# Moving the y1 and feature loads of a two-layer graph kernel from ScalarE's queue to SyncE's, and evicting each block product in one piece

## The chip, the cores and the metric

The kernel runs on one core of a Trainium2 chip. A core has TensorE (matrix products; PE in the profile, its weight loads PEld), VectorE (DVE), ScalarE (ACT), GpSimd (POOL) and SyncE (SP), each with an instruction stream of its own that runs strictly in order, and sixteen DMA engines. SP and ScalarE both issue DMAs here, each on a queue of its own (q1 and q10). Engines wait for each other through semaphores: an instruction that waits holds up all that stands behind it on its engine, DMA issues included. The metric is the device time of one execution in microseconds (us).

## What is computed

Two graph layers on 1250 nodes with 1024 features, over 41250 edges (src, dst), with a normalised input and a residual:

```python
def _sage_sum(h, src, dst, Ws, Wn, b):
    h_neigh = jax.ops.segment_sum(h[src], dst, num_segments=N_NODES)
    return h @ Ws + h_neigh @ Wn + b
...
h = jnp.maximum(_layernorm(x, axis=-1), 0.0)
h = _sage_sum(h, src, dst, Ws1, Wn1, b1)
h = _sage_sum(h, src, dst, Ws2, Wn2, b2)
return x + h
```

## The kernel before

Neighbour sums are products with a matrix AT of edge counts (1250 by 1250), and they commute with the weights, so y = h Wn is formed first and AT y is the neighbour part. Every fp32 operand is split in a high half (a rounding copy, made by ScalarE) and a low half (the rest, made by VectorE or GpSimd), and each product is three matmuls, or two with AT.

**Stage one** (to 170 us): y1 = h Wn1 in 20 tiles (two halves of the columns by ten node tiles; tiles 0 to 7 come first, then 8 and 9 in turns, and so on), with the counting of edges between them. ScalarE copies a finished tile from PSUM into one of two buffers y1_out (`save_y1`) and issues its store to y1_dram. SP meanwhile loads "windows" of edges, eight small DMAs for each of ten groups, and eight slabs of Wn1 for the second half (`sync_order`). GpSimd, VectorE and ScalarE turn windows and slabs into operands in the same order.

**Stage two** (172 to 372 us): eight feature tiles j, each 72 matmuls of the weights W_st(j) with h (L1155) and 60 of y_st(j), a column block of y1, with AT (L1163). W_st and y_st have one buffer each. So W_st(j+1) can be loaded once the 72 matmuls are done (semaphore wst_used) and y_st(j+1) once the 60 are (h1_done). ScalarE issues both loads (L711, L720, L722), rounds them (L728, L764, L765) and copies the finished tile into h1T (`h1_save`, L770); VectorE makes the low halves (L979, L982, L984). Beside it, the second layer's weights are prepared: 40 sums of quarters of Ws2 and Wn2 (five for each of eight batches). SP loads four quarters (L474), GpSimd adds two (prep_sum, L617), ScalarE rounds the sum (`prepare_high`, L779), GpSimd makes the low half (L622), and SP stores both to sums_dram (`store_sums`, L487). There are five buffers. GpSimd does sum i, then the low half i-2. The next batch's quarters are loaded behind the store of the third sum of a batch. ScalarE takes the sums in parts (`prepared`), two parts a feature tile, 13 in all.

**Stage three** (from 372.7 us): the second layer by seven block products for each of two matrices, as in Strassen's scheme: 14 products (`SEQUENCE`) of four steps k, each step five tiles of three matmuls (L1192). Left operands are blocks of h1T or GpSimd's sums of them (L650), right operands come from sums_dram or the weights. There are eight PSUM banks for five tiles a product, so the first tiles of a product must be evicted (L1009, or L798 on ScalarE) before the fourth and fifth tile of the next can begin. Before the products, SP loads b2 and x into the output s2, and VectorE adds the bias to half of it (L991). The last stage (L1208, from 563 us) adds the neighbour part.

Of the kernel before, what the change touches and what calls it, by code (L numbers as in the profile page):

```python
# [69 lines left out]
PARTS = 2 * (KF - 1) - 1  # L70
# [123 lines left out]
def sync_order():  # L194
# [3 lines left out]
    for p, event in enumerate(stage1_order()):  # L198
# [6 lines left out]
        if p in ends and ends[p] == NT - 1:  # L205
            yield ("windows", EARLY + 1)
# [26 lines left out]
def gnn_kernel(nc, x, src, dst, ws1, wn1, b1, ws2, wn2, b2, out):  # L233
# [5 lines left out]
    with ctx:  # L239
# [159 lines left out]
        def _(sp):  # L399
# [44 lines left out]

            sp.wait_ge(rows_saved, 32)
            sp.wait_ge(row_found, 1)
            for a in range(EARLY - 1):
                load_windows(a)

            def load_w_st():  # L450
                sp.dma_start(W_st_raw[:, LO, :, :], ws1[:, 0:P].rearrange("(k p) c -> p k c", p=P)).then_inc(wst_in, 16)

            for what, n in sync_order():
# [3 lines left out]
                elif what == "w_st":  # L457
                    sp.wait_ge(w_used, KF - 1 + 2)
                    load_w_st()
                else:  # L460
                    load_windows(n)
# [30 lines left out]
            load_quarters(0)  # L492
            for part in range(1, PARTS + 1):
                store_sums(part)
# [43 lines left out]
        def _(pool):  # L538
# [86 lines left out]
            pool.wait_ge(y1_done, 2 * NT)  # L625
# [30 lines left out]
        def _(act):  # L656
# [5 lines left out]
            def save_y1(i):  # L662
                (half, t), r = divmod(i, NT), rows_of(i % NT)
# [44 lines left out]

            def load_w_st(j):
                act.wait_ge(wst_used, j)  # L710
                act.dma_start(W_st_raw[:, LO, :, :],  # L711
                              ws1[:, j * P:(j + 1) * P].rearrange("(k p) c -> p k c", p=P)).then_inc(wst_in, 16)

            def load_y_st(j):
                if j:
                    act.wait_ge(h1_done, j)
                else:
                    act.wait_ge(y1_saved[0], NT * 16)
                    act.wait_ge(y1_saved[1], NT * 16)
                act.dma_start(y_st_raw[:, LO, 0:NT - 1, :],  # L720
                              y1_dram[0:(NT - 1) * P, j * P:(j + 1) * P].rearrange("(s p) c -> p s c", p=P)).then_inc(yst_in, 16)
                act.dma_start(y_st_raw[:LAST, LO, NT - 1, :],  # L722
                              y1_dram[(NT - 1) * P:N, j * P:(j + 1) * P]).then_inc(yst_in, 16)
# [516 lines left out]
```

## Time and profile before

| | |
|---|---|
| median of 3 runs | 660.21 us (660.18 to 660.24) |
| the profiled execution | 660.24 us, its span 658.4 us |
| PE busy | 637.4 us, 97% of the span |
| ACT busy | 175.7 us |
| DVE busy | 280.3 us |
| POOL busy | 212.4 us |
| DMA queues q1 (SP), q10 (ScalarE) | 76.08 MB, 13.91 MB |

Busy time is that of the engine's own instructions; issuing a DMA and waiting are not counted. Times in a timeline are microseconds from the start of the span.

### The profile page before, as it was taken

To read this page: it belongs to the slowest core of one execution; us is meant where nothing else is said; L and a number is where in the kernel's file an instruction comes from. 1 tells how busy PE (TensorE), PEld (TensorE's weight loads), DVE (VectorE), ACT (ScalarE), POOL (GpSimd) and SP (SyncE) were. 2 spreads that over 40 slices of the span, in tenths; PEclk is the share of its full clock that TensorE was granted. 3 is DMA by queue.
4 is the path that set the end of the run, shared out by engine and by line. 5 is a ranking of instruction groups with operands and counts; after the bars stand their busy time and mean duration, and the time that the engine had idled before them with its cause. 6 is when DMAs were issued, how large, how long until landed. Compare 5 with 4: busy or idle time off the path is not lost.

```text
span 658.4 us, 8500 instructions
## 1 busy us (share of the span) xinstructions
PE 637.4 (97%) x3280; PEld 555.4 (84%) x3280; DVE 280.3 (43%) x386; ACT 175.7 (27%) x292; POOL 212.4 (32%) x201
## 2 busy tenths in 40 slices
PE   3799999999899999999999999999999999999997
PEld 2688778887799999999999988888888888887885
DVE  2653799783111211120122383325287987611111
ACT  5444343222213313323233121311334433100000
POOL 5432335000247656775680157103214013000000
PEclk9899999999999999999999999999999999999999
DMA  8622330001446766566755766455422243011111
GB/s 276 216 40 56 85 112 33 33 33 62 137 135 196 258 222 232 199 223 202 259 216 176 246 223 231 157 159 160 127 81 69 76 160 96 33 54 59 61 48 62
DMA packets 62724, 90.61 MB, mean 138 GB/s; under 512 B 16545, under 2 KB 34987, under 8 KB 62678
## 3 DMA queue, kind: packets, MB, share of 16 engines
q1 hardware_dynamic: 42342, 76.08, 34.6%
q10 hardware_dynamic: 20336, 13.91, 6.8%
q8 instruction: 30, 0.49, 0.3%
q14 instruction: 16, 0.13, 0.1%
HBM read 58.49 MB, written 31.48 MB: 137 GB/s over the span
## 4 chain that ended last, share of the span: by engine, by line
PE 62%; DMA 1%; DVE 0%; ACT 0%; POOL 0%; issue 0%; SPq 0%; DVEq 0%
PE PS L1192 29%; PE PS L1208 14%; PE PS L1155 10%; PE PS L1163 9%; DMA quarters<-ws_in 1%; DVE W_st L979 0%; POOL prep_sum L617 0%; ACT W_st L728 0%; DVE s L1047 0%; ACT prep L779 0%; SPq L487 0%; DVEq L1046 0%
## 5 line engine op out<-in xcount | busy, mean ns | idle before, releaser
L1192 PE MATMUL PS<-right,left 128*128 128x512 f32 x840 | 190.6, 389 | 0.0
L1192 PEld LDWEIGHTS PS<-right,left 128*128 128x128 f32 x840 | 157.8, 188 | 32.6
L1067 PE MATMUL PS<-W,HT 128*128 128x512 f32 (+1 forms) x480 | 123.0, 406 | 2.5 <-issue 2.4
L1155 PE MATMUL PS<-HT,W_st 128*128 128x416 f32 (+1 forms) x576 | 110.4, 352 | 2.4 <-issue 1.7
L1155 PEld LDWEIGHTS PS<-HT,W_st 128*128 128x128 f32 x576 | 107.9, 188 | 4.0 <-issue 3.1
L1067 PEld LDWEIGHTS PS<-W,HT 128*128 128x128 f32 (+1 forms) x480 | 87.8, 190 | 22.0 <-issue 2.8
L1163 PE MATMUL PS<-AT,y_st 128*128 128x416 f32 (+2 forms) x480 | 92.1, 351 | 0.0
L1163 PEld LDWEIGHTS PS<-AT,y_st 128*128 128x128 f32 (+1 forms) x480 | 90.0, 188 | 0.7
L650 POOL TENSOR_TENSOR left_sum<-h1T 128x640 f32<-128x640 f32 x24 | 41.9, 1746 | 149.9 <-PE PS L1192 120.0
L617 POOL TENSOR_TENSOR prep_sum<-quarters 128x512 f32<-128x512 f32 x40 | 51.6, 1293 | 102.8 <-PE PS L1067 62.8
L1208 PE MATMUL PS<-y_high,AT 128*128 128x512 f32 (+1 forms) x200 | 78.4, 392 | 0.0
L1208 PE MATMUL PS<-y_low,AT 128*128 128x512 f32 (+1 forms) x200 | 78.4, 392 | 0.0
L622 POOL TENSOR_TENSOR prep<-prep_sum,prep 128x512 fp32r<-128x512 f32 x40 | 60.7, 1520 | 25.9 <-ACT prep L779 25.9
L979 DVE TENSOR_TENSOR W_st<-W_st_raw,W_st 128x1024 fp32r<-128x1024 f32 x8 | 14.4, 1798 | 85.2 <-ACT W_st L728 85.2
L1208 PEld LDWEIGHTS PS<-y_low,AT 128*128 128x128 f32 (+1 forms) x200 | 37.2, 186 | 8.8
L1047 DVE TENSOR_TENSOR s<-s,PS 128x512 f32<-128x512 f32 (+1 forms) x20 | 13.7, 687 | 72.0 <-PE PS L1208 72.0
L1208 PEld LDWEIGHTS PS<-y_high,AT 128*128 128x128 f32 (+1 forms) x200 | 37.1, 185 | 8.7
L982 DVE TENSOR_TENSOR y_st<-y_st_raw,y_st 128x1152 fp32r<-128x1152 f32 x8 | 10.9, 1358 | 77.7 <-ACT y_st L765 77.7
L779 ACT ACTIVATE prep<-prep_sum 128x512 fp32r<-128x512 f32 x40 | 23.6, 624 | 64.8 <-POOL prep_sum L617 35.7
L1009 DVE TENSOR_TENSOR s<-s,PS 128x512 f32<-128x512 f32 (+1 forms) x60 | 37.2, 681 | 6.5 <-PE PS L1192 4.5
L924 DVE TENSOR_TENSOR hot_n<-iota_n,pair_key 128x1600 f16<-128x1600 f16 x40 | 39.4, 985 | 0.0
L922 DVE TENSOR_TENSOR hot_m<-iota_m,pair_m 128x1280 f16<-128x1280 f16 x40 | 33.0, 826 | 9.3 <-PE PS L1059 9.2
(79 smaller groups left out, 452.1 us busy)
## 6 DMA issues: line engine op xcount, KB each, us to landing
sums_dram<-prep SPq DMA_DIRECT2D x40, 512.0 KB, 2.9
right<-sums_dram SPq DMA_DIRECT2D x40, 512.0 KB, 3.5
y_dram<-y_out ACTq DMA_DIRECT2D x18, 256.0 KB, 2.1
y_st_raw<-y_dram ACTq DMA_DIRECT2D x8, 576.0 KB
s<-x_in SPq DMA_DIRECT2D x18, 256.0 KB
out<-s SPq DMA_DIRECT2D x18, 256.0 KB
W_raw<-wn_in SPq DMA_DIRECT2D x16, 256.0 KB, 4.0
xin<-x_in SPq DMA_DIRECT2D x8, 512.0 KB, 12.2
```

The costliest lines, as they stand in the source:

```text
L617: nc.gpsimd.tensor_tensor(prep_sum[:, i % PREP, LO, :], quarters[:, QUARTERS.index(a), :], quarters[:, QUARTERS.index(b), :], op).then_inc ...
L622: nc.gpsimd.tensor_tensor(prep[:, i % PREP, LO, :], prep_sum[:, i % PREP, LO, :], prep[:, i % PREP, HI, :].bitcast(F32), ALU.subtract).the ...
L650: nc.gpsimd.tensor_tensor(left_sum[:, k, LO, :], h1_block(*a, k), h1_block(*b, k), op).then_inc(left_summed, 1)
L779: nc.scalar.activation(prep[:, i % PREP, HI, :], prep_sum[:, i % PREP, LO, :], ACT.Copy).then_inc(prep_hi, 1)
L922: nc.vector.tensor_tensor(hot_m[:, u % HOT, :, :, :], iota_m[:, :, :].unsqueeze(1).to_broadcast([P, ROW, P, 2]), pair_m[:, u, :, :].unsque ...
L924: nc.vector.tensor_tensor(hot_n[:, u % HOT, :, :, :], iota_n[:, :, :].unsqueeze(1).to_broadcast([P, ROW, NCOL, 2]), pair_key[:, u, :, :].u ...
L1009: nc.vector.tensor_tensor(c, c, PS[:r, BANKS2[g % 8], :], op).then_inc(dve_evicted, 1)
L1067: ins = nc.tensor.matmul(PS[:r, bank, :], HT[:, a, k, t * P:t * P + r], W[:, k, b, :], start=first and m == 0, stop=last and m == 2)
L1155: ins = nc.tensor.matmul(PS[:, banks[c], 0:w_], W_st[:, a, k, :], HT[:, b, k, o_:o_ + w_], start=k == 0 and m == 0, stop=False)
L1163: ins = nc.tensor.matmul(PS[:, banks[c], 0:w_], y_st[:r, part, s, :].bitcast(dt), AT[:r, s, o_:o_ + w_].bitcast(dt), start=False, stop=s = ...
L1192: ins = nc.tensor.matmul(PS[:, BANKS2[g % 8], :], left[:, k, a, i * P:(i + 1) * P], right[:, KB - 1 - k, b, :], start=k == 0 and j == 0, s ...
L1208: ins = nc.tensor.matmul(PS[:rows_of(t), BANKS2[g % 8], :], AT[:r, s, t * P:t * P + rows_of(t)].bitcast(dt), y.bitcast(dt), start=s == 0 a ...
```

## The change

Four things are done at once.

1. SP stores the y1 tiles and loads W_st and y_st. In stage one a store of y1 stands in SP's order after the windows of the group before, and later at the end of each tile. In stage two SP's loads and its stores of sums are written in one loop over j.
2. ScalarE only rounds and copies. In stage two it rounds W_st first and then the part, y_st before it copies h1T; the parts are now 14.
3. GpSimd no longer waits for the end of stage one before the first sum; the first quarters are loaded by SP after the first y_st.
4. In stage three the ten results of a product are evicted in one piece after the operands of the next product's third step, where two of five tiles used to go ahead of them.

```diff
-PARTS = 2 * (KF - 1) - 1
+PARTS = 2 * (KF - 1)
...
+            save_y1(0)
             sp.wait_ge(rows_saved, 32)
             sp.wait_ge(row_found, 1)
-            for a in range(EARLY - 1):
-                load_windows(a)
...
+            for i in range(1, EARLY):
+                load_windows(i - 1)
+                save_y1(i)
...
-            load_quarters(0)
-            for part in range(1, PARTS + 1):
-                store_sums(part)
+            for j in range(KF):
+                if j:
+                    sp.wait_ge(wst_used, j)
+                    load_w_st(j)
+                    store_sums(2 * j - 1)
+                sp.wait_ge(y1_saved[0], NT * 16)
+                sp.wait_ge(y1_saved[1], NT * 16)
+                if j:
+                    sp.wait_ge(h1_done, j)
+                sp.dma_start(y_st_raw[:, LO, 0:NT - 1, :],
+                             y1_dram[0:(NT - 1) * P, j * P:(j + 1) * P].rearrange("(s p) c -> p s c", p=P)).then_inc(yst_in, 16)
+                sp.dma_start(y_st_raw[:LAST, LO, NT - 1, :],
+                             y1_dram[(NT - 1) * P:N, j * P:(j + 1) * P]).then_inc(yst_in, 16)
+                if j:
+                    store_sums(2 * j)
+                else:
+                    load_quarters(0)
...
-            pool.wait_ge(y1_done, 2 * NT)
...
-                act.wait_ge(y1_freed, Y1_BANKS + i + 1)
-                act.dma_start(y1_dram[t * P:t * P + r, half * HALF:(half + 1) * HALF],
-                              y1_out[:r, i % 2, :]).then_inc(y1_saved[i % 2], 16)
...
             for j in range(KF - 1):
-                load_w_st(j + 1)
+                w_st_high(j + 1)
                 prepare_high(2 * j + 1)
-                w_st_high(j + 1)
-                load_y_st(j + 1)
+                y_st_high(j + 1)
                 h1_save(j, j % 2)
-                y_st_high(j + 1)
                 prepare_high(2 * j + 2)
...
-                if k == 2 and n >= KB:
-                    evict(p - 1, range(2))
...
                 if k == 2 and n >= KB:
-                    evict(p - 1, range(2, MB))
+                    evict(p - 1)
```

The last two pieces are the same on ScalarE and VectorE.

How SP's instructions stand in stage two, from the first quarters to the third feature tile. Before (sums_dram<-prep is a store of a sum, quarters a reload):

```order
191 L474 DMA quarters<-ws_in 128x512 x4
192 L487 DMA sums_dram<-prep 128x1024 x3
193 L474 DMA quarters<-ws_in 128x512 x4
194 L487 DMA sums_dram<-prep 128x1024 x5
195 L474 DMA quarters<-ws_in 128x512 x4
```

And with the change:

```order
208 L462 DMA W_st_raw<-ws_in 128x8x128
209 L501 DMA sums_dram<-prep 128x1024 x3
210 L488 DMA quarters<-ws_in 128x512 x4
211 L515 DMA y_st_raw<-y_dram 128x9x128
212 L517 DMA y_st_raw<-y_dram 98x128
213 L501 DMA sums_dram<-prep 128x1024 x3
214 L462 DMA W_st_raw<-ws_in 128x8x128
215 L501 DMA sums_dram<-prep 128x1024 x2
216 L488 DMA quarters<-ws_in 128x512 x4
217 L501 DMA sums_dram<-prep 128x1024
218 L515 DMA y_st_raw<-y_dram 128x9x128
219 L517 DMA y_st_raw<-y_dram 98x128
```

Each feature load now stands between stores of sums.

ScalarE over one feature tile. Before:

```order
106 L711 DMA W_st_raw<-ws_in 128x8x128
107 L779 ACTIVATE prep<-prep_sum 128x512 x3
108 L728 ACTIVATE W_st<-W_st_raw 128x1024
109 L720 DMA y_st_raw<-y_dram 128x9x128
110 L722 DMA y_st_raw<-y_dram 98x128
111 L770 ACTIVATE h1T<-PS,b_sb 128x416 x2
112 L770 ACTIVATE h1T<-PS,b_sb 128x418
113 L764 ACTIVATE y_st<-y_st_raw 128x1152
114 L765 ACTIVATE y_st<-y_st_raw 98x128
115 L779 ACTIVATE prep<-prep_sum 128x512 x3
```

And with the change:

```order
81 L736 ACTIVATE W_st<-W_st_raw 128x1024
82 L786 ACTIVATE prep<-prep_sum 128x512 x3
83 L772 ACTIVATE y_st<-y_st_raw 128x1152
84 L773 ACTIVATE y_st<-y_st_raw 98x128
85 L778 ACTIVATE h1T<-PS,b_sb 128x416 x2
86 L778 ACTIVATE h1T<-PS,b_sb 128x418
87 L786 ACTIVATE prep<-prep_sum 128x512 x3
```

Both DMA issues are gone from it, and the part of sums stands behind the weights.

VectorE in stage three, where product 9 is evicted beside the operands of product 10 (left and right are the low halves, s_92<-s_92,PS an eviction). Before:

```order
794 L1028 TENSOR_TENSOR left<-left_sum,left 128x640
795 L1032 TENSOR_TENSOR right<-right_sum,right 128x512
796 L1028 TENSOR_TENSOR left<-left_sum,left 128x640
797 L1032 TENSOR_TENSOR right<-right_sum,right 128x512
798 L1009 TENSOR_TENSOR s_92<-s_92,PS 128x512 x4
799 L1028 TENSOR_TENSOR left<-left_sum,left 128x640
800 L1032 TENSOR_TENSOR right<-right_sum,right 128x512
801 L1009 TENSOR_TENSOR s_92<-s_92,PS 128x512 x6
```

And with the change:

```order
783 L1029 TENSOR_TENSOR left<-left_sum,left 128x640
784 L1033 TENSOR_TENSOR right<-right_sum,right 128x512
785 L1029 TENSOR_TENSOR left<-left_sum,left 128x640
786 L1033 TENSOR_TENSOR right<-right_sum,right 128x512
787 L1029 TENSOR_TENSOR left<-left_sum,left 128x640
788 L1033 TENSOR_TENSOR right<-right_sum,right 128x512
789 L1012 TENSOR_TENSOR s_92<-s_92,PS 128x512 x10
```

The four evictions of the first two tiles moved behind the third pair of low halves.

## Rows read from the trace of the kernel before

**Rows 1.** The chain that ended last: start us, length us, what.

```profile
347.68 13.66 PE PS L1155 x72
361.34 11.38 PE PS L1163 x60
372.72 190.43 PE PS L1192 x840
```

**Rows 2.** Who waited for whom: us in total, times, longest.

```profile
PEld PS L1067 <- ACT y_out L667: 0.9, 2, 0.5
...
PE PS L1155 <- DVE W_st L979: 0.7, 1, 0.7
```

**Rows 3.** The same view of SP's own waits.

```profile
SPq L487 <- POOL prep L622: 151.7, 40, 24.0
```

**Rows 4.** W_st and y_st: ns least/median/most, first and last start; then landing.

```profile
L979 DVE TENSOR_TENSOR W_st<-W_st_raw,W_st x8: 1226/1934/2258, 168.2 to 343.0; 128x1024 fp32r<-128x1024 f32 x8
...
DMA to landing us min/median/max: 3.8/4.4/5.3
...
L982 DVE TENSOR_TENSOR y_st<-y_st_raw,y_st x8: 1357/1358/1360, 179.0 to 355.9; 128x1152 fp32r<-128x1152 f32 x8
L984 DVE TENSOR_TENSOR y_st<-y_st_raw,y_st x8: 284/1381/1386, 180.2 to 357.1; 98x128 fp32r<-98x128 f32 x8
```

**Rows 5.** DMA issues of the page: count, KB each, us to landing.

```profile
sums_dram<-prep SPq DMA_DIRECT2D x40, 512.0 KB, 2.9
```

**Rows 6.** Timeline of ScalarE: start us, length us, operation, [idle before <- releaser].

```profile
73.03 0.60 ACT L667 ACTIVATE y_out<-PS 128x512 f32<-128x512 f32 x1 [1.93 <-PE PS L1067]
...
197.37 0.37 ACTq L720 DMA_DIRECT2D y_st_raw<-y_dram  x1
...
204.22 1.17 ACT L764 ACTIVATE y_st<-y_st_raw 128x1152 fp32r<-128x1152 f32 x1 [3.50 <-DMA y_st_raw<-y_dram]
...
205.49 1.66 ACT L779 ACTIVATE prep<-prep_sum 128x512 fp32r<-128x512 f32 x3
...
222.02 0.37 ACTq L720 DMA_DIRECT2D y_st_raw<-y_dram  x1
...
223.07 1.61 ACT L770 ACTIVATE h1T<-PS,b_sb 128x416 f32<-128x416 f32 x3 [6.00 <-issue]
...
226.46 1.17 ACT L764 ACTIVATE y_st<-y_st_raw 128x1152 fp32r<-128x1152 f32 x1 [1.78 <-DMA y_st_raw<-y_dram]
```

**Rows 7.** Timeline of GpSimd in stage two.

```profile
206.18 1.94 POOL L622 TENSOR_TENSOR prep<-prep_sum,prep 128x512 fp32r<-128x512 f32 x1 [2.73 <-ACT prep L779]
...
211.88 1.30 POOL L622 TENSOR_TENSOR prep<-prep_sum,prep 128x512 fp32r<-128x512 f32 x1
...
220.89 1.29 POOL L617 TENSOR_TENSOR prep_sum<-quarters 128x512 f32<-128x512 f32 x1 [5.18 <-DMA quarters<-ws_in]
```

**Rows 8.** Timeline of SP, stages one and two.

```profile
74.66 4.23 SPq L408 DMA_DIRECT2D W_raw<-wn_in  x3
79.63 4.05 SPq L442 DMA_DIRECT2D window_edges<-edge_rows  x8
...
216.09 2.29 SPq L474 DMA_DIRECT2D quarters<-ws_in  x4
```

**Rows 9.** Windows: us, PE, PEld, DVE, ACT, POOL busy, granted clock, DMA share, GB/s.

```profile
18.80:22.20 3.40, 0.00 (x0) 0.00 (x0) 3.33 (x11) 1.83 (x3) 2.12 (x3) 1.00 1.03 403
22.30:28.00 5.70, 5.70 (x22) 4.63 (x23) 4.63 (x7) 1.27 (x2) 4.95 (x4) 0.70 0.53 137
```

**Rows 10.** Timeline of VectorE where stage three begins.

```profile
373.56 8.85 DVE L991 TENSOR_TENSOR s<-s,b_sb 128x512 f32<-128x512 f32 x10 [13.20 <-DMA s<-x_in]
```

**Rows 11.** Timeline of VectorE and ScalarE ahead of product 10.

```profile
502.14 2.05 DVE L1032 TENSOR_TENSOR right<-right_sum,right 128x512 fp32r<-128x512 f32 x1
...
506.12 2.48 DVE L1009 TENSOR_TENSOR s<-s,PS 128x512 f32<-128x512 f32 x4 [0.19 <-PE PS L1192]
...
507.39 0.74 ACT L826 ACTIVATE left<-left_sum 128x640 fp32r<-128x640 f32 x1 [2.19 <-POOL left_sum L650]
```

More of the change, by code:

```diff
@@ L204, in sync_order @@
             yield ("w_st", 0)
-        if p in ends and ends[p] == NT - 1:
-            yield ("windows", EARLY + 1)
+        if p in ends:
+            yield ("y1", ends[p])
+            if ends[p] == NT - 1:
+                yield ("windows", EARLY + 1)
 def scalar_order():
@@ L458, in _ @@
                     sp.wait_ge(w_used, KF - 1 + 2)
-                    load_w_st()
+                    load_w_st(0)
+                elif what == "windows":
+                    load_windows(n)
                 else:
-                    load_windows(n)
+                    save_y1(n)
             sp.wait_ge(flag_ready, 1)
@@ L662, in save_y1 @@
             def save_y1(i):
-                (half, t), r = divmod(i, NT), rows_of(i % NT)
+                r = rows_of(i % NT)
                 act.wait_ge(y1_done, i + 1)
@@ L771, in h1_save @@
                                          ACT.Identity, bias=b1_sb[:, bass.ds(j, 1)]).then_inc(h1_freed, 1)
-            load_y_st(0)
             act.wait_ge(consts_in, 16)
@@ L781, in _, with evict @@
             for j in range(KF - 1):
-                load_w_st(j + 1)
+                w_st_high(j + 1)
                 prepare_high(2 * j + 1)
-                w_st_high(j + 1)
-                load_y_st(j + 1)
+                y_st_high(j + 1)
                 h1_save(j, j % 2)
-                y_st_high(j + 1)
                 prepare_high(2 * j + 2)
-            def evict(p, tiles):
+            def evict(p):
                 for q, i, row, col, _, engine in evictions():
-                    if q == p and i in tiles and engine == "ACT":
+                    if q == p and engine == "ACT":
                         g = p * MB + i
@@ L830, in _ @@
                 if k == 2 and n >= KB:
-                    evict(p - 1, range(2, MB))
+                    evict(p - 1)
                 if 11 * KB <= n < 11 * KB + NT:
                     y2_split_high(0, n - 11 * KB)
-            evict(len(SEQUENCE) - 1, range(MB))
+            evict(len(SEQUENCE) - 1)
             for t in range(NT):
@@ L993, in _, with evict @@
             done = [0]
-            def evict(p, tiles):
+            def evict(p):
                 what = SEQUENCE[p][0]
                 for q, i, row, col, op, engine in evictions():
-                    if q == p and i in tiles and engine == "DVE":
+                    if q == p and engine == "DVE":
                         g, t = p * MB + i, row * MB + i
@@ L1022, in _ @@
                         add_bias(t)
-                if k == 2 and n >= KB:
-                    evict(p - 1, range(2))
                 if new_left(p):
@@ L1034, in _ @@
                 if k == 2 and n >= KB:
-                    evict(p - 1, range(2, MB))
+                    evict(p - 1)
                 if 11 * KB <= n < 11 * KB + NT:
                     y2_split_low(0, n - 11 * KB)
-            evict(len(SEQUENCE) - 1, range(MB))
+            evict(len(SEQUENCE) - 1)
             for t in range(NT):
```

24 lines of the change are left out of this document (8 added, 16 removed).

## The prediction

> **What bounds the kernel now.** I read the chain of waits first. From 247 us to the end it is TensorE almost without a break: 13.66 us of weight products and 11.38 us of neighbour products for each of the eight feature tiles, then 190.43 us for the fourteen block products [rows 1]. So the stages behind 172 us run back to back, and nothing can be gained there but 0.7 us before one feature tile, and in stage one 0.9 us on a y1 copy [rows 2]. Anything that delays an operand past its product costs its full delay. Then I read who waits on SP. It spends 151.7 us, in 40 waits, standing before the stores of prepared sums until GpSimd has finished each [rows 3]. That costs nothing today, because no operand of the feature tiles stands behind those waits: their loads are issued by ScalarE. The question is what the change puts behind them.
>
> **The order of the sums.** With 14 parts, floor(14i/40)+1 is the part of sum i. Twelve parts hold three sums, parts 7 and 14 hold two. SP now goes, for tile j: wait until tile j-1 has used its weights, load W_st(j), store part 2j-1, wait until tile j-1 is done, load y_st(j), store part 2j. ScalarE rounds a part only after W_st, or after y_st and the copy of h1T. So W_st(j+1) can't be issued before part 2j is stored, which can't happen before y_st(j) has landed, and that load stands behind part 2j-1, which needs W_st(j). All is one ring. I price one turn of it.
>
> Weight half, from the issue of W_st to the issue of y_st: landing 4.4 us in the median [rows 4], for which I take 4.9, since a store of 512 KB has just gone out on the same queue (landing 2.9 [rows 5], half of it transfer, my estimate); rounding 1.0; then the burst of a part. The burst is read from 205.49, where ScalarE starts three roundings, to 213.18, where GpSimd ends the third low half: 7.7 us, because GpSimd alternates a low half with the next sum [rows 6, 7]. Sum of the half: 13.6 us.
>
> Neighbour half: landing 4.4 us (222.02 to 226.46) and again 0.5; rounding 1.3 (204.22 to 205.49); h1T copy 1.6 [rows 6]; the burst 7.0, as VectorE is no longer in the way (the first low half took 1.94 us beside VectorE's, 1.30 otherwise [rows 7]). Sum: 14.8 us.
>
> A turn is 28.4 us, and TensorE's own period is 25.04. Six turns from the first W_st to the seventh are 170.4, less 2.5 for part 7, which has one pair of GpSimd steps fewer: 167.9 us. To that come the reloads of the quarters, issued by SP at every third sum of a batch of five (sums 2, 7, 12, ...):
> - In parts 3, 5, 10 and 12 a later low half of the same part stands in GpSimd's order behind a sum that needs the reloaded quarters. From the issue of a reload to the next sum are 4.8 us (216.09 to 220.89 [rows 7, 8]); with that sum and the low half 7.6 after the store, in place of 2.5. Four times 5.1 is 20.4 us.
> - In parts 1, 6 and 8 the reload is the last thing before the feature load. Its issue is 2.3 us, and a y_st load just behind a reload took 6.9 us to land (197.37 to 204.22 [rows 6]) and not 4.4; less the 0.5 that I have counted, 4.2 each, 12.6 us.
>
> In sum 200.9 us. The first W_st of the ring goes out at 185.9, so the seventh goes out at 386.8; before it went out one period ahead of the last, at 361.34-25.04 = 336.3 [rows 1]. Tile 7 then gets its weights 4.9+1.0+1.35 later (1.23 us is the shortest low half of W_st [rows 4], and a little for the signal), at 394.1, after a wait of several us.
>
> After such a wait the clock counts too. TensorE did nothing from 18.8 to 22.2 us, and in the 5.7 us behind that its granted clock was 0.70 in the mean, so part of it ran at 1.2 GHz and the rest at 2.4: 30% of 5.7, 1.7 us lost [rows 9]. Inside the ring this is free, since the ring and not TensorE sets the pace; at its last turn it is paid. So the weights of tile 7 are used at 394.1+13.66+1.7 = 409.5. Its y_st is issued at 400.4 and ready at 400.4+4.9+1.3+1.7 = 408.3 (low halves 1.36+0.28 [rows 4]), just in time. Stage two ends at 409.5+11.4 = 420.9 against 372.72: **plus 48.2 us**.
>
> **The start of the block products.** Part 14 is rounded after y_st(7) and the h1T copy, at 408.2; two low halves end at 411.5, the last store lands at 414.4, three loads of right operands take 1.4 to issue, and only at 415.8 can SP send b2 and the ten x loads. Before, those went out at 361.34, and VectorE could start its ten bias additions 12.2 us later, at 373.56; they took 8.85 us [rows 1, 10]. Now they start at about 428.0 to 430.9 (the three right loads are still being moved); I take 429.5. The additions end at 438.3, the first left operand of the second product behind them at 439.1. That product is due 13.60 us (190.43/14) after the first, at 434.5: **plus 4.7, and 1.7 for the clock**, 6.4 us.
>
> **The merged evictions.** A block product has five tiles of 0.68 us a step. Product p needs the banks of the first two tiles of p-1 at 2.04 and 2.72 us after its start. VectorE emptied them first; now the low halves of the third step come first. Product 10 starts at 372.72+136.02 = 508.74. ScalarE's left half of that step ends at 508.13 [rows 11], the low half at 508.95; the low half of the right operand then meets GpSimd and took 2.05 us in the same position two steps earlier [rows 11], so it ends at 511.0. Two additions a tile at 0.61 (four took 2.48 [rows 11]) bring tile 0 to 512.25 against 510.78 and tile 1 to 513.5: 2.0 us lost. Products 8 and 11 lose 0.35 each by the same working without the slow step. Product 1 would lose 0.5 to 1.3, but its start is late and slow already; I count nothing. The others have no right operand to round or have one addition a tile. **Plus 2.7 us**, with 0 if VectorE catches up and 5 if the slow step comes each time.
>
> **Stage one.** The y1 saves leave ScalarE (0.6 us of copy each is left) and enter SP between the window loads. Eight window loads take 4.05 us [rows 8]. Windows 7 used to be issued straight behind windows 6; now they stand behind the save of tile 7, whose copy ends at 73.6 [rows 6], and fill 74.7 to 78.8, so the first slab of the second half goes out 4.1 us late (74.66 before [rows 8]), and lands 3 us later, at 81.8. ScalarE stands in order before it, then before the fourth slab, 1.6 us late; its y1 copy of tile 8 comes 1.8 us late. TensorE waited for that copy a little already. **Plus 1.6 us**, between 0 and 3. The lifted wait of GpSimd for the end of stage one gives nothing: its quarters now arrive after y1 is saved, about 179 us, where its first sum ran at 170, and ScalarE takes none before 190.
>
> **Sum.** 1.6 + 48.2 + 6.4 + 2.7 = 58.9. The profiled execution itself took 660.24 us (span 658.4), the median is 660.21: 719 us.
>
> **What a page says against it.** Two loads of a kind behave the same whoever issues them, as far as the transfer goes: the W_st load of SP and those of ScalarE landed in 3.8 to 5.3 us [rows 4]. The Trainium skill, "DMA: Bandwidth & Descriptors", section "Issuing engines are not separate DMA queues", goes further: issuing on several engines at once only saves the sequencer time of starting transfers, usually small. By that rule the move is nearly free. It is my first rival.
>
> **The rivals.**
> 1. The loads are hidden (chance 6%). W_st may be issued 11.38-(4.4+1.0+1.3) = 4.6 us late and y_st 13.66-(4.4+1.3+1.7) = 6.2 late before TensorE waits. If SP's stores stayed inside that, only stage one and the evictions would be left: 660.2+1.6+3.2 (product 1 counted at 0.5) = 665. For it speaks that GpSimd has idle time; against it the wait of 151.7 us on SP [rows 3].
> 2. Faster (2%). W_st is now rounded ahead of the sums, which closes the gap of 0.7, and ScalarE without DMA issues may end the 0.9: 660.2-1.6 = 658.6. It decides if every feature load stays within the 4.6 and 6.2 above and the evictions cost nothing.
> 3. A shorter ring (11%): the loads land in 3.8 and 4.4, every burst is 7.0, the reloads ahead cost their issue alone. The sum of 200.9 becomes 180.6, which gives 699, and 690 if the block products start without the 6.4 and part of the evictions.
> 4. A longer ring (14%): landings of 5.3 and 6.9 and bursts of 7.7 throughout, reload waits of 6.5: about 227, which gives 745.
>
> **How the numbers follow.** The ring as priced, within some 15 us, has 65%; with most of cases 3 and 4 the range is 690 to 742. About 2% for within 0.2% of now. Such a difference, 1.3 us, is about the least that a measurement of this kernel can tell from none. Faster 2%, same 2%, slower 96%.
>
> **What would show it.** In the profile after: TensorE idle before the weight products of most of seven tiles, released by W_st's low half, 3 to 8 us each, and in tiles 2 and 3 before the neighbour products too; y_st loads issued some 9 to 14 us after the tile before is done; bias additions starting 8 us or more after the first block product; waits of 0.3 to 2 us in products 8, 10 and 11. I am wrong if W_st goes out within 4.6 us of its signal throughout, or if the transfers behind a store land much later than 5 us.

## The result and the profile after

The changed kernel takes **726.19 us** in the median of four runs (722.48 to 727.0), the kernel before, beside it on the same chip, 660.19 (660.16 to 660.24). The ratio is 1.0989, with a 95% interval of 1.0951 to 1.1027: 10% slower. I had said 719.0, between 690 and 742. The profiled execution took 719.67 us, with a span of 717.9, and the sum in the prediction was made against a profiled execution too (660.24, span 658.4). So the budget is one of spans, 59.5 us:

| part of the program | before, us | after, us | difference | forecast |
|---|---|---|---|---|
| up to the first weight product of stage two | 171.89 | 172.81 | +0.9 | +1.6 |
| stage two | 200.83 | 248.73 | +47.9 | +48.2 |
| fourteen block products | 190.42 | 201.03 | +10.6 | +9.1 |
| the last products and the end | 95.3 | 95.3 | 0 | 0 |

Who waited for whom on TensorE, in the changed kernel (us in total, times, longest), is what [rows 2] showed of before:

```profile
PE PS L1156 <- DVE W_st L982: 23.7, 5, 7.3
...
PE PS L1164 <- DVE y_st L987: 11.0, 4, 5.8
PE PS L1193 <- DVE s L1012: 2.7, 5, 1.5
PE PS L1193 <- DVE left L1029: 2.6, 1, 2.6
PE PS L1193 <- DMA right<-sums_dram: 2.1, 1, 2.1
```

TensorE waits 23.7 us for weights and 11.0 for neighbour rows in stage two, where before it waited 0.7. That is 34.0 us of the 47.9. The rest is seen in the windows of the changed kernel (us, length, then busy time of TensorE, its weight loads, VectorE, ScalarE and GpSimd, the granted clock, the DMA share, GB/s), first stage two, then the block products, then the weight phases of tiles 2 and 7:

```profile
172.40:421.50 249.10, 214.03 (x1056) 208.41 (x1057) 26.32 (x27) 52.75 (x89) 105.55 (x81) 0.92 0.48 162
421.50:622.50 201.00, 193.34 (x843) 156.93 (x842) 115.37 (x167) 55.80 (x89) 57.37 (x34) 1.00 0.44 145
226.29:241.57 15.28, 15.27 (x72) 14.73 (x72) 0.00 (x0) 0.15 (x1) 7.30 (x6) 0.89 0.66 212
394.92:410.33 15.41, 15.41 (x73) 15.16 (x74) 1.56 (x2) 4.04 (x8) 6.36 (x6) 0.89 0.44 145
```

The matmuls of stage two are the same in number, but TensorE is busy with them for 214.03 us where it was 200.12, at a mean granted clock of 0.92 and not 1.00. So 34.0 us are waits and 13.9 us the same work taking longer, a part of it at the lower clock: 47.9. The DMA share is 0.48 at 162 GB/s. Before, it was 0.61 at 210 GB/s, with a little more moved in less time, so in stage two the transfers are not what got scarce.

Where the waits come from is seen in one turn, from the W_st load of tile 6 to that of tile 7. SP in the changed kernel (start us, time spent issuing, what, how many):

```profile
354.23 0.43 SPq L462 DMA_DIRECT2D W_st_raw<-ws_in  x1
362.33 5.27 SPq L501 DMA_DIRECT2D sums_dram<-prep  x3
367.71 0.37 SPq L515 DMA_DIRECT2D y_st_raw<-y_dram  x1
368.12 1.10 SPq L517 DMA_DIRECT2D y_st_raw<-y_dram  x1
377.49 0.32 SPq L501 DMA_DIRECT2D sums_dram<-prep  x1
377.85 2.24 SPq L488 DMA_DIRECT2D quarters<-wn_in  x4
384.98 2.83 SPq L501 DMA_DIRECT2D sums_dram<-prep  x2
387.85 0.43 SPq L462 DMA_DIRECT2D W_st_raw<-ws_in  x1
```

ScalarE in the same turn (start, length, what, and in brackets its idle time and what ended it):

```profile
358.85 1.06 ACT L736 ACTIVATE W_st<-W_st_raw 128x1024 fp32r<-128x1024 f32 x1 [15.09 <-DMA W_st_raw<-ws_in]
359.81 1.65 ACT L786 ACTIVATE prep<-prep_sum 128x512 fp32r<-128x512 f32 x3
372.71 1.17 ACT L772 ACTIVATE y_st<-y_st_raw 128x1152 fp32r<-128x1152 f32 x1 [11.25 <-DMA y_st_raw<-y_dram]
...
373.99 1.59 ACT L778 ACTIVATE h1T<-PS,b_sb 128x416 f32<-128x416 f32 x3
375.45 1.68 ACT L786 ACTIVATE prep<-prep_sum 128x512 fp32r<-128x512 f32 x3
392.45 1.06 ACT L736 ACTIVATE W_st<-W_st_raw 128x1024 fp32r<-128x1024 f32 x1 [15.32 <-DMA W_st_raw<-ws_in]
```

ScalarE stands idle for 11 and 15 us at a time, each time until a load lands, and SP can't issue that load before it has stored what ScalarE rounds. That is the ring. Its weight half, 354.23 to 367.71, is 13.5 us long, where I had 13.6. Its neighbour half, 367.71 to 387.85, is 20.1; part 12 has a reload in it, for which I had 14.8 and 5.1. The chain that ended last passes through the same piece, from the store ahead of the reload to the first weight product of tile 7 (start, length, what):

```profile
377.49 0.32 SPq L501
...
377.85 3.80 DMA quarters<-wn_in
...
387.85 4.58 DMA W_st_raw<-ws_in
...
392.45 1.06 ACT W_st L736
...
393.54 1.24 DVE W_st L982
```

In [rows 1] there was nothing but TensorE at this point. Now the chain runs SP, DMA, GpSimd (in the lines left out), SP, DMA, ScalarE, VectorE.

SP's seven W_st loads of the ring go out at 186.53, 219.07, 252.53, 288.55, 318.60, 354.23 and 387.85 us: **201.3 us, where I had 200.9**. SP now stands 181.1 us before its stores ([rows 3]: 151.7), still 40 waits.

The start of the block products on TensorE:

```profile
434.01 3.65 PE L1193 MATMUL PS<-right,left 128*128 128x512 f32 x15 [2.08 <-DMA right<-sums_dram]
440.31 2.37 PE L1193 MATMUL PS<-right,left 128*128 128x512 f32 x9 [2.65 <-DVE left L1029]
443.06 0.94 PE L1193 MATMUL PS<-right,left 128*128 128x512 f32 x3 [0.39 <-DVE s L1012]
...
568.53 0.94 PE L1193 MATMUL PS<-right,left 128*128 128x512 f32 x3 [1.50 <-DVE s L1012]
```

The first line is a wait that the prediction doesn't have. The fourth and last step of the first product waits 2.08 us for its right operand. SP's rows show why, its fourth right load standing behind b2 and the ten x loads:

```profile
415.21 1.27 SPq L531 DMA_DIRECT2D right<-sums_dram  x3
416.52 0.91 SPq L547 DMA_DIRECT2D b_sb<-b_in  x2
417.48 5.25 SPq L538 DMA_DIRECT2D s<-x_in  x10
422.77 15.24 SPq L531 DMA_DIRECT2D right<-sums_dram  x5
```

It goes out at 422.77, behind everything that the last stores had held up, and takes 11.1 us to land, where the median of the right loads here is 5.5: the DMA share from 421.5 to 432.0 us is 0.99 at 354 GB/s, so at this place, other than in stage two, the transfers of x are what it stands behind. b2 was forecast at 415.8 and went out at 416.52. The second wait is for the left operand behind VectorE's bias additions, as forecast. The last line is the slow step of product 10.

### The profile page after: what moved, and what is told of

It is laid out like the page before. It is cut to its first block and busy times, and to the rows that moved or that the text cites. A ratio compares the mean times of both kernels' runs of the same rounds, so it can differ in the third digit from the quotient of the medians.

```text
span 717.9 us, 8507 instructions
## 1 busy us (share of the span) xinstructions
PE 655.6 (91%) x3280; PEld 565.7 (79%) x3280; DVE 268.0 (37%) x386; ACT 171.7 (24%) x292; POOL 213.3 (30%) x201
## 2 busy tenths in 40 slices
DMA packets 62724, 90.61 MB, mean 126 GB/s; under 512 B 16545, under 2 KB 34987, under 8 KB 62678
## 3 DMA queue, kind: packets, MB, share of 16 engines
q1 hardware_dynamic: 62678, 89.99, 38.0%
## 5 line engine op out<-in xcount | busy, mean ns | idle before, releaser
L1193 PE MATMUL PS<-right,left 128*128 128x512 f32 x840 | 193.4, 390 | 7.7 <-DVE s L1012 2.7
L1156 PE MATMUL PS<-HT,W_st 128*128 128x416 f32 (+1 forms) x576 | 118.4, 369 | 24.1 <-DVE W_st L982 23.7
L1156 PEld LDWEIGHTS PS<-HT,W_st 128*128 128x128 f32 x576 | 114.8, 201 | 27.5 <-issue 26.1
L1164 PE MATMUL PS<-AT,y_st 128*128 128x416 f32 (+2 forms) x480 | 96.8, 363 | 11.0 <-DVE y_st L987 11.0
L1164 PEld LDWEIGHTS PS<-AT,y_st 128*128 128x128 f32 (+1 forms) x480 | 93.5, 196 | 13.7 <-DVE y_st L987 12.4
L677 POOL TENSOR_TENSOR left_sum<-h1T 128x640 f32<-128x640 f32 x24 | 44.3, 1847 | 140.3 <-PE PS L1193 127.7
L650 POOL TENSOR_TENSOR prep<-prep_sum,prep 128x512 fp32r<-128x512 f32 x40 | 55.0, 1377 | 90.1 <-ACT prep L786 90.1
L982 DVE TENSOR_TENSOR W_st<-W_st_raw,W_st 128x1024 fp32r<-128x1024 f32 x8 | 9.8, 1225 | 105.7 <-ACT W_st L736 105.7
L829 ACT ACTIVATE left<-left_sum 128x640 fp32r<-128x640 f32 x24 | 17.8, 740 | 70.4 <-POOL left_sum L677 70.4
```

Source lines behind the costliest of these rows:

```text
L650: nc.gpsimd.tensor_tensor(prep[:, i % PREP, LO, :], prep_sum[:, i % PREP, LO, :], prep[:, i % PREP, HI, :].bitcast(F32), ALU.subtract).the ...
L677: nc.gpsimd.tensor_tensor(left_sum[:, k, LO, :], h1_block(*a, k), h1_block(*b, k), op).then_inc(left_summed, 1)
L829: nc.scalar.activation(left[:, k, HI, :], whole, ACT.Copy).then_inc(left_hi, 1)
L1156: ins = nc.tensor.matmul(PS[:, banks[c], 0:w_], W_st[:, a, k, :], HT[:, b, k, o_:o_ + w_], start=k == 0 and m == 0, stop=False)
L1164: ins = nc.tensor.matmul(PS[:, banks[c], 0:w_], y_st[:r, part, s, :].bitcast(dt), AT[:r, s, o_:o_ + w_].bitcast(dt), start=False, stop=s = ...
L1193: ins = nc.tensor.matmul(PS[:, BANKS2[g % 8], :], left[:, k, a, i * P:(i + 1) * P], right[:, KB - 1 - k, b, :], start=k == 0 and j == 0, s ...
```

## The experiments

They ran on three other chips. Each is compared with the kernel before on its own chip: 660.82 us (seven runs) for `e3`, `e5`, `e6` and `e8`; 660.77 (29 runs) for `e1`, `e2` and `e7`; 659.93 (17 runs) for `e9` to `e12`; 661.14 (17 runs) for `e13`.

**e3_ring_only** has the moved loads, the fourteen parts, ScalarE's new order and GpSimd's lifted wait, with the y1 saves back on ScalarE and the evictions in two pieces.

```diff
-            save_y1(0)
...
-            for i in range(1, EARLY):
-                load_windows(i - 1)
-                save_y1(i)
+            for a in range(EARLY - 1):
+                load_windows(a)
...
+                if k == 2 and n >= KB:
+                    evict(p - 1, range(2))
```

> The changed kernel with stage one and the evictions put back as before: only the move of the W_st and y_st loads to SP between its stores, ScalarE's new order, the 14 parts and GpSimd's lifted wait are left. My theory (ring): nearly all of the loss stands, 660.2 + 48 for the ring + 6 for the late start of the block products = 715, up to 722 if the ring runs as in the slower executions of the changed kernel. Rival (the issuing engine doesn't matter, the loss is in stage one and the evictions): 660 to 662.

Measured 717.57 us (714.86 to 721.21), ratio 1.0879 (1.083 to 1.0928). The ring has 200.3 us between its first and seventh W_st load, TensorE waits 21.8 us for W_st and 11.1 for y_st, then 4.5 for the left operand and 1.5 for the right one. The two other parts of the change are needed for little of the loss: of 63 to 66 us by the medians, 57 are here.

**e8_changed_again** is the changed kernel once more, beside `e3`.

> The changed kernel once more, for its spread (719.7 to 727.0 in five executions, where the kernel before lies within 0.1) and for a second profile. Ring theory: the ring sums some 40 transfers and small waits in series, so its length varies by some us; 719 to 727 again, and where a profile is longer than the first, the excess lies in stage two's waits for W_st and y_st, not in the block products. Rival (the clock falls more often): the same waits, but more half-clock time of TensorE.

Measured 723.89 us (720.8 to 729.19), ratio 1.0971 (1.0909 to 1.1033), with a profiled span of 722.5. The ring is 201.3 us again. My expectation for the excess over the first profile missed: stage two has 0.5 us of it, stage one 0.6 and the block products 3.5. In this execution the slow step came twice, in products 8 and 10 (TensorE, same columns as above):

```profile
543.43 0.94 PE L1193 MATMUL PS<-right,left 128*128 128x512 f32 x3 [1.68 <-DVE s L1012]
...
573.10 0.93 PE L1193 MATMUL PS<-right,left 128*128 128x512 f32 x3 [1.67 <-DVE s L1012]
```

In the first profile of the changed kernel product 8 lost 0.26 there. So a part of the run-to-run spread of this kernel is whether that collision happens. The wait for the left operand was 3.15 and not 2.65, and TensorE's busy time in the block products 195.7 and not 193.4. The rival of the expectation, more time at the lower clock, has its part too: behind the wait of 3.15 the granted clock was 0.50 for 2.6 us and 0.57 for the next 4.0, some 3 us lost, while in the first profile it stayed at 1.00 behind the wait of 2.65.

**e5_loads_first** asks whether the load on SP's queue costs, or the waits ahead of it. In the changed kernel both feature loads of a tile now go ahead of both of its stores.

```diff
                     load_w_st(j)
-                    store_sums(2 * j - 1)
...
                 if j:
+                    store_sums(2 * j - 1)
                     store_sums(2 * j)
```

> The changed kernel, where SP issues W_st(j), then y_st(j), and only then stores parts 2j-1 and 2j; all DMAs stay on SP's queue, and every byte is moved as before. Ring theory: no load of y_st stands behind a store any more, W_st only behind those of the tile before, some 1 to 5 us late against 4.6 us of room, so 663 to 678, the rest in the tiles whose part waits for a reload. Rival (one queue for all 90 MB makes the loads land late, whatever SP waits for): 705 to 726, as the changed kernel.

Measured 681.38 us (680.59 to 682.41), ratio 1.0323 (1.0301 to 1.0346). Two thirds of the loss are gone with the number of DMAs on SP unchanged. There is no wait for y_st left, and of the weights (who waited for whom, as above):

```profile
PE PS L1156 <- DVE W_st L982: 10.4, 4, 6.4
```

It stayed somewhat over the expected 663 to 678: W_st(j+1) still stands behind both stores of tile j, and the seven loads take 169.5 us from first to last, where six periods of TensorE are 150.2.

**e6_no_reload** prices the reloads. The quarters are loaded once; the later loads are left out.

```diff
                     if q == LOAD_AT and batch + 1 < len(BATCHES):
-                        load_quarters(batch + 1)
...
-                    pool.wait_ge(quarter_in[QUARTERS.index(block_)], 16 * (batch + 1))
+                    pool.wait_ge(quarter_in[QUARTERS.index(block_)], 16)
```

> The changed kernel without the seven reloads of the quarters behind the first batch (their DMAs and the wait for them are left out, so the sums of the later batches are those of the first). Ring theory: the 20.4 us of waits for a reload and the 12.6 us of reloads just ahead of a feature load go, 33 of 201 us; the ring then turns in 28 us against TensorE's 25: 719 - 33 = 686, between 682 and 693. Rival (the loss is that ScalarE and GpSimd take their turns later, reloads are hidden): 715 to 726.

Measured 692.19 us (691.16 to 693.42), ratio 1.0477 (1.0451 to 1.0502). The ring without reloads takes 172.6 us, where the prediction's six turns less 2.5 are 167.9. The reloads then are 201.3 - 172.6 = 28.7 us of the ring, where I had 20.4 + 12.6 = 33.0. The turns without part 7 are 28.6 to 30.1, against 28.4 forecast. Both terms are off by over 4 us and in opposite directions; where, is said below.

This run also shows that the length of a wait alone doesn't give the price of the clock. Two weight phases behind waits of nearly one length (windows of `e6`, columns as above):

```profile
338.12:351.80 13.68, 13.67 (x72) 13.30 (x72) 0.85 (x1) 2.40 (x6) 7.25 (x6) 1.00 0.49 164
366.89:382.42 15.53, 15.53 (x73) 15.12 (x74) 1.56 (x2) 4.05 (x8) 6.47 (x6) 0.89 0.43 144
```

TensorE had waited 2.51 us before the first and 2.62 before the second. The first cost nothing, the second 1.9 us at a mean granted clock of 0.89.

**e9_half_later** keeps every DMA of the changed kernel on SP but stores each part half a tile later, so that a feature load never stands behind a store whose part is rounded behind the load before it.

```diff
                     load_w_st(j)
-                    store_sums(2 * j - 1)
+                    store_sums(2 * j - 2)
...
-                    store_sums(2 * j)
+                    store_sums(2 * j - 1)
...
+            store_sums(PARTS)
```

> The changed kernel, where SP stores each part of sums half a feature tile later: W_st(j), then part 2j-2, y_st(j), then part 2j-1, and part 14 at the end. Every load still goes out on SP's queue between the same stores; only no load stands behind a store whose part isn't rounded yet. Ring theory: the ring is cut, no wait of TensorE for W_st or y_st is left but a few tenths, and stage one and the whole evictions remain: 664 to 669. Rival (what remained in the run with the loads first, 681, is the shared queue itself): 675 to 685.

Measured 669.3 us (667.78 to 672.14), ratio 1.0149 (1.012 to 1.0178). Stage two of `e9` in one window, columns as above:

```profile
172.20:373.50 201.30, 201.29 (x1073) 199.90 (x1074) 31.12 (x27) 55.51 (x91) 106.18 (x82) 1.00 0.59 206
```

TensorE is busy for 201.29 of 201.30 us, at the full clock: the ring is gone and stage two costs nothing. What is left of the loss, 9.4 us by the medians, lies in the block products (200.8 us and not 190.4, with waits of 2.9 for the evictions, 1.9 for the right operand, 1.2 for the left one) and is what other runs below take apart.

The window reaches 3.8 us into the block products, which begin at 369.74. Stage two itself took 197.5 us here, 3.3 less than in the kernel before, though nearly nothing was waited for in either. TensorE has two paces at the same granted clock of 1.00. The kernel before shows both, the first feature tiles 24.65 us apart, the later ones 25.04 (TensorE in `before`):

```profile
197.17 13.61 PE L1155 MATMUL PS<-HT,W_st 128*128 128x416 f32 x72
...
221.82 13.61 PE L1155 MATMUL PS<-HT,W_st 128*128 128x416 f32 x72
...
297.45 13.82 PE L1155 MATMUL PS<-HT,W_st 128*128 128x416 f32 x72
...
322.49 13.82 PE L1155 MATMUL PS<-HT,W_st 128*128 128x416 f32 x72
```

In `e9` the tiles behind the first are all 24.65 apart, in `e10` and `e13` all 25.04. What sets the pace, no run shows. It can move stage two by 3 us from one execution to the next, so a small difference is to be read from the medians and not from two profiles.

**e1_evict_whole** is the kernel before with the evictions in one piece, the only edit.

```diff
-                if k == 2 and n >= KB:
-                    evict(p - 1, range(2))
...
-                    evict(p - 1, range(2, MB))
+                    evict(p - 1, range(MB))
```

> The kernel before, with the evictions of a block product in one piece behind the operands of the third step, nothing else. My theory: VectorE frees the first two banks late in products 1 (0.5), 8 (0.35), 10 (2.0) and 11 (0.35): 663.4, ratio 1.005. Rival (VectorE catches up, the banks are free in time): 660.2, no wait of TensorE for an eviction in the profile.

Measured 665.24 us (663.48 to 667.98, twelve runs), ratio 1.0061 (1.0039 to 1.0083): 4.0 us, between 2.6 and 5.5. The forecast is inside, as 2.7 and as the 3.2 that it is with product 1 counted. In its profile the slow step is in product 8 and not in product 10. The timeline of `e1` there, a row each of TensorE, VectorE and GpSimd:

```profile
485.32 0.93 PE L1188 MATMUL PS<-right,left 128*128 128x512 f32 x3 [1.68 <-DVE s L1007]
...
481.92 2.06 DVE L1028 TENSOR_TENSOR right<-right_sum,right 128x512 fp32r<-128x512 f32 x1
...
481.69 1.74 POOL L650 TENSOR_TENSOR left_sum<-h1T 128x640 f32<-128x640 f32 x1 [1.32 <-PE PS L1188]
```

VectorE's subtraction starts 0.23 us after GpSimd's sum and takes 2.06 us, while in product 10 of the same run it took 0.69. In the changed kernel it is the other way round, slow in product 10. The VectorE operation reads both operands from SBUF. The Trainium skill, "SBUF — State Buffer", section "SBUF: two separate sides", says that such an operation and a GpSimd operation that reads SBUF share one exclusive port pair, and that whichever starts first blocks the other for its whole length. The rows agree: the slow one started second, and in product 10 of `e1` the VectorE operation started at 512.82, GpSimd's at 512.97, and VectorE's took 0.69.

**e2_saves_on_sp** is the kernel before with the y1 saves issued by SP.

```diff
+            save_y1(0)
...
-            for a in range(EARLY - 1):
-                load_windows(a)
+            for i in range(1, EARLY):
+                load_windows(i - 1)
+                save_y1(i)
```

> The kernel before, with the stores of y1 on SP between the window loads, nothing else. My theory: the slabs of the second half come up to 4 us later and ScalarE stands before them, so the y1 copies of tiles 8 and 9 are late: 1.6 us at most, 661.8; the profile of the changed kernel showed stage two begin only 0.9 later, so 661.1 is as likely. Rival (ScalarE, freed from 20 issues, gains): 659.5 or less.

Measured 661.62 us (659.52 to 665.7, twelve runs), ratio 1.0016 (0.999 to 1.0042). That can't be told from no change. Its profile begins stage two at 172.79 us, 0.9 later than the kernel before, as the changed kernel's did (172.81).

**e10_half_later_split** is `e9` with the evictions split again (their `+` lines as in `e3`).

> The same with the evictions split again as in the kernel before; stage one stays on SP. Theory: some 3 to 4 us less than the run before it, 661 to 664, the kernel before within its spread. Rival: loads on SP cost issue time of their own, 667 or more.

Measured 669.39 us (667.85 to 670.72), ratio 1.0128 (1.0104 to 1.0153), so the expected 661 to 664 missed by over 5 us. TensorE waits for no eviction now, but longer for the first left operand of the second product (who waited for whom on TensorE in `e10`):

```profile
PE PS L1198 <- DVE left L1034: 4.9, 1, 4.9
```

SP in `e10` shows what is late. The last two parts are stored, then the right operands are loaded, and only then b2 and the x tiles:

```profile
353.76 10.16 SPq L501 DMA_DIRECT2D sums_dram<-prep  x5
366.35 1.27 SPq L532 DMA_DIRECT2D right<-sums_dram  x3
367.67 0.98 SPq L548 DMA_DIRECT2D b_sb<-b_in  x2
```

b2 goes out 7.2 us ahead of the block products (367.67 and 374.90), where the kernel before sent it 11.2 us ahead. That is so in `e9` too, which sends it 4.8 us ahead (364.93 and 369.74), and the two lose nearly the same there: the second product begins 18.9 us after the first in `e10` and 18.8 in `e9`, where 13.6 is the rate. So that the split evictions didn't pay is not explained by this wait alone. Behind it the granted clock in `e10` was 0.53 for 6.2 us, 2.9 us lost, and stage two ran at the slower pace, 2.8 us longer than in the profile of `e9`. Whether that holds for the other executions is not shown.

**e11_late_bias** puts that delay alone into the kernel before: b2 and the first ten x loads wait for the last tile's end instead of the last use of weights.

```diff
-            sp.wait_ge(wst_used, KF)
+            sp.wait_ge(h1_done, KF)
```

> The kernel before with one thing late: SP sends b2 and the first ten x loads when the last feature tile is done and not when its weights are used, 11.4 us later. Theory: the x lands some 12.2 us after the first block product begins, the ten bias additions end at 21, the first left operand of the second product at 21.8, due at 13.6: 8.2 us lost, a clock loss of about 1.7 behind that, and 0 to 3 for the right operand whose load stands behind the x: 669 to 673. Rival (the additions are hidden): 660.8.

Measured 667.27 us (665.48 to 670.81), ratio 1.0095 (1.0068 to 1.0122), 6.3 us where 9 to 13 was expected. TensorE in `e11`:

```profile
PE PS L1192 <- DMA right<-sums_dram: 4.4, 1, 4.4
```

Lateness at this place costs, but through another door than the one I had named. Nothing waits for the bias additions, which start at 389.24 and take 6.11 us. The wait is for a right operand whose load stands behind the late x loads. TensorE's busy time in the block products rises from 190.6 to 193.5 besides, with a granted clock of 0.75 in the 8.9 us behind the wait. It is the 2.08 us wait of the changed kernel, made larger, and the same step of the first product.

**e13_thirteen_parts** takes the last part away. It is `e10` with the sums in thirteen parts as in the kernel before, so that one part, and not two, is stored behind tile 7's last load. Its expectation calls `e10` "the run before last but two".

```diff
-PARTS = 2 * (KF - 1)
+PARTS = 2 * (KF - 1) - 1
...
-            store_sums(PARTS)
```

> The kernel of the run before last but two (all loads on SP, parts stored half a feature tile later, evictions split) with 13 parts, as before the change, so that the last sum is stored half a feature tile earlier. Theory: what was left of 669.4, a wait of 4.9 us for the first left operand of the second block product and the clock loss behind it, goes, as the bias additions start in time: 661 to 663, a microsecond above before for stage one. Rival (loads on SP have a price of their own): 667 or more.

Measured 660.61 us (656.76 to 663.03, twelve runs), ratio 0.9986 (0.996 to 1.0012): no difference from the kernel before. The DMA queue of `e13` (packets, MB, share of 16 engines):

```profile
q1 hardware_dynamic: 62678, 89.99, 40.8%
```

b2 goes out at 364.17 here, 11.2 us ahead of the block products (375.35) as in the kernel before. All 62678 packets go through SP's queue, as many as in the changed kernel, W_st lands 4.3 us after its issue (4.4 before, 4.6 in the changed kernel), and TensorE waits for nothing in stage two or in the block products. Here the Trainium skill, "DMA: Bandwidth & Descriptors", section "Issuing engines are not separate DMA queues", is borne out: issuing from one more engine saves only the time to start the DMAs. `e13`, where SP starts them all, costs nothing. The rival that I built on it failed in the changed kernel because the cost of the ring is no transfer or issue time. It is SP standing in order at a wait.

**e7_w_first** and **e12_w_first_again** try the one part of the change that looked useful: the kernel before with W_st rounded ahead of the sums.

```diff
             for j in range(KF - 1):
                 load_w_st(j + 1)
-                prepare_high(2 * j + 1)
                 w_st_high(j + 1)
+                prepare_high(2 * j + 1)
```

> The kernel before, where ScalarE rounds W_st ahead of the part of sums and not behind it; the loads stay with ScalarE. My theory: the one gap of 0.7 us in stage two goes, 659.5, and no other wait appears. Rival: the sums come later, GpSimd and so the stores slip, and a later load waits: 660.2 or more.

> The kernel before with W_st rounded ahead of the sums, a second time, since its ratio of 0.998 was not told from 1 by the first. Theory: 0.7 to 1.5 us less than before, as the gaps before W_st are closed. Rival: no difference, 1.000.

Measured 659.58 us (655.67 to 662.96), ratio 0.9979 (0.9952 to 1.0007), and on another chip 658.55 (655.84 to 661.98), ratio 0.9979 (0.9956 to 1.0003), twelve runs each. The wait of 0.7 us for W_st [rows 2] is in neither profile. Both say 0.2% faster, and each interval just includes no change, so a gain of about 1 us is likely and not shown. The two profiles are 4.1 us apart (spans of 654.4 and 658.5) with the same kernel, and 3.0 of that is the pace of stage two: behind the first tile they are 24.65 us apart in `e7` and 25.04 in `e12`.

## Why the prediction was right

**The bound.** Right. Stage two had no slack, and what delays an operand there costs in full: `e9` and `e13` have no delay and no loss in stage two, the changed kernel 47.9 us.

**The ring.** Right in mechanism and in sum, 201.3 us against 200.9, the weights of tile 7 used at 394.92 against 394.1. Some of that closeness is luck: `e6` puts the plain ring at 172.6 (forecast 167.9) and the reloads at 28.7 (forecast 33.0), and the whole sum, 59.5 against 58.9, is closer than its terms. SP's times in `e6` show what the plain turn lacked. Its six weight halves are 78.4 us in sum, where my terms give 79.1, but its six neighbour halves 94.1 and not 88.8: the y_st loads landed in 5.0 to 6.4 us, 33.3 in sum, where I had 4.9 each, 29.4. W_st landed in 4.0 to 4.7. Set against `e6` half by half, the four waits for a reload cost 4.8 to 6.0 us each in the changed kernel, 20.7 in sum (forecast 20.4). The three reloads ahead of a load cost 9.5 and not 12.6. Behind parts 6 and 8 that load is W_st, which landed in 6.1 and 5.7 us, and I had priced it by the 6.9 of a y_st load.

**The start of the block products.** The sum of the wait is right, 4.7 forecast and 2.08 + 2.65 = 4.7 measured, but the step behind it failed. I had the bias additions alone set the time: start 429.5, 8.85 us long [rows 10]. They started at 432.93 and took 6.58:

```profile
432.93 6.58 DVE L994 TENSOR_TENSOR s<-s,b_sb 128x512 f32<-128x512 f32 x10 [13.82 <-DMA s<-x_in]
```

The start was 3.4 us later and the length 2.3 shorter than taken, so their end (439.5 by this row) came 1.2 late. The duration of [rows 10] didn't carry over to another place, and the rows point at GpSimd. In the kernel before, two of its sums stand beside the additions:

```profile
376.28 1.80 POOL L650 TENSOR_TENSOR left_sum<-h1T 128x640 f32<-128x640 f32 x1 [29.96 <-issue]
379.63 1.63 POOL L650 TENSOR_TENSOR left_sum<-h1T 128x640 f32<-128x640 f32 x1 [1.54 <-PE PS L1192]
```

The additions read two SBUF operands, like the subtraction under `e1`, and took 8.85 us. In `e11` no sum stands beside them, and they took 6.11; in the changed kernel one sum ends 0.62 us after they begin, and they took 6.58; in `e8` it ends 1.15 us after, and they took 7.11; in `e10`, beside two sums again, they took 8.82. The sums wait for TensorE, so where TensorE stands still the additions are short. The first 2.08 us, the right operand behind the x loads, were not in my sum at all, and `e11` shows that this wait alone can make a loss of that size. It would be wrong to read the 4.7 as confirmation of the additions.

**The evictions.** Forecast 2.7, measured 3.0 by the waits (2.7 and 0.3 us) in the first profile and 4.0 (2.6 to 5.5) alone in `e1`. Product 10 lost 1.76 (forecast 2.0), products 8 and 11 lost 0.26 each (0.35 each), and product 1, which I counted at nothing, 0.65. The slow step changes place from run to run, and `e8` has it twice, as the upper end of my range assumed.

**The clock.** I paid 1.7 us at the last turn, and 1.7 is what tile 7's weight phase lost (15.41 against 13.66). The other 1.7, behind the first wait of the block products, failed in the first profile: the granted clock of the block products was 1.00. TensorE was still busy with them for 193.4 us and not 190.6. Each stretch between two waits took longer than its matmuls do in a row, three of them 0.94 us and not 0.68, fifteen 3.65 and not 3.40, and the nine stretches add up to the 2.8. So a loss near the size of that term was there, and the clock was not its reason. In `e8`, as said, the clock did fall there. Inside the ring TensorE's busy time rose by 13.9 us, and, as argued, that cost no time of its own but at the last turn, since the ring set the pace; no run tests that alone.

**Stage one.** Forecast 1.6, measured 0.9. The delay of the slabs was larger than I had (80.46 against 78.8 for the first of the second half), and TensorE's wait for the y1 copy of tile 8 came as said:

```profile
91.86 2.67 PE L1068 MATMUL PS<-W,HT 128*128 128x512 f32 x9 [0.41 <-ACT y_out L694]
```

The end of stage one is 2.2 us late, but the gap ahead of stage two shrank from 1.71 to 0.45 us, which I hadn't counted.

**The rivals.** The hidden loads (665) and the faster kernel (658.6) fell: SP's in-order waits reach far beyond the 4.6 and 6.2 us of slack, and TensorE waited nine times in stage two. Of the longer ring nothing came true, with 201.3 us against some 227. The sum of the shorter one is 181.4 by its own terms and not 180.6, which changes nothing. That the loads are free was right only for the transfers, and `e13` shows that an order of SP's queue exists in which all of it is free.

**Left open.** The median of the changed kernel, 726.19, lies 6.5 us above its own first profiled execution. `e8` explains part of such a spread by the slow step coming twice and by the clock behind the first wait of the block products, and the rest isn't settled. Not settled either is why `e10` was no faster than `e9`, what sets TensorE's pace in stage two, what decides whether a wait of 2 or 3 us costs clock, nor whether the early rounding of W_st gains its 1 us.

## What to carry to other kernels

When a load is moved to another engine's queue, price the waits that stand ahead of it there. A queue that idles in a wait for 152 us is only free for work that needs nothing from the engine it waits for; follow the release of that wait back, and if it comes round to the load that you put behind it, you have a ring whose length replaces the old period. Often the order within the queue decides and not the queue itself: here stores moved by half a tile took away the 48 us of stage two, and one part fewer, with the evictions split again, took away the rest.

A duration in a profile belongs to its neighbours as well: ten additions took 8.85, 6.58 and 6.11 us in three places, by how long GpSimd worked beside them.

## What the hardware showed that I had not expected

- A VectorE subtraction of two SBUF operands takes 0.69 us, or 2.06 when a GpSimd sum has started up to 0.23 us earlier, and which of two products meets it changes from one execution of a kernel to the next. It moves the time by about 1.4 us each.
- Two stalls of TensorE of 2.51 and 2.62 us ahead of equal work were followed by granted clocks of 1.00 and 0.89, with no cost and with 1.9 us (`e6`). One of 1.88 us was followed by 0.68 over 5.3 us (`e9`), one of 2.65 by 1.00 (the changed kernel).
- At a granted clock of 1.00 the same 132 matmuls of a feature tile took 24.65 or 25.04 us, up to 3 us over stage two, in one kernel from one execution to the next.
- The W_st loads of 512 KB landed in 4.2 to 4.7 us in the median where they shared a queue with 40 stores, and in 4.4 where ScalarE's queue had all but one of them.
